# Where gate and up stand in a slot, and when weights are decoded and turned, in phase B of a two-layer FFN kernel

## What was changed

In phase B, `gate_up` moves from the end of a slot to a place before the last two chunks of `down`; ScalarE and VectorE do its silu and product in the middle of the same slot and its split in the next. Decode steps go by a rate per slot (one less after the turn of a down unit), and a unit is turned at the end of the first slot before which all its steps are done. `wt`, the turned gate or up unit, has two buffers, and the ring of lines has four places where it had five. `evac_ga` comes at the end of ScalarE's slot. In phase A the order of the work stays.

```diff
-    RING = COMBOS - 2
+    RING = COMBOS - 3
...
-    FIRST = [2, 0, 0, 0, 0, 0]
-    SPANS = [14, 16, 16, 15, 15, 0]
...
-    TURN_AT = {-1: PHASE_A_UNITS}
-    for g, units in enumerate(BY_GROUP):
-        for i in range(len(units)):
-            TURN_AT[NT * g + FIRST[g] + i * SPANS[g] // len(units)] = len(UNITS) + i
...
+    RATE = [3.6, 4.35, 4.35, 4.35, 4.4]
+    TURN_AT, STEPS_B = {-1: PHASE_A_UNITS}, []
+    done, spare = STEPS_AT[NT], 0.0
+    for slot in range(NT * (NG - 1)):
+        spare += RATE[slot // NT] - (slot - 1 in TURN_AT and UNITS[TURN_AT[slot - 1]][0] == "d")
+        steps = max(0, min(int(spare), len(STEP) - done))
+        STEPS_B.append(steps)
+        spare, done = spare - steps, done + steps
+        n = max(TURN_AT.values()) + 1
+        if n < NU and DONE[n + 1] <= done - (steps if UNITS[n][0] != "d" else steps):
+            TURN_AT[slot] = n
...
-        wt = sb("wt", [P, DC, P], F32)
+        wt = sb("wt", [P, 2, DC, P], F32)
...
-                wait(act, ga_mm, m)
-                act.activation(wt[:, :, :], ps_t[:, :].rearrange("p (q i) -> p q i", q=DC), ACT.Copy
+                wait(act, ga_mm, m - 1)
+                act.activation(wt[:, m % 2, :, :], ps_t[:, :].rearrange("p (q i) -> p q i", q=DC), ACT.Copy
...
@@ scalar, per slot
-                    works = gate_ups_at((slot - 1) // NT, (slot - 1) % NT // TPB, (slot - 1) % TPB) if slot else []
+                    works = gate_ups_at(g, t // TPB, t % TPB)
                     before = TURN_AT.get(slot - 1)
-                    steps = steps_by(slot) - steps_by(slot - 1)
-                    for work in works:
-                        silu(*work)
+                    steps = STEPS_B[slot]
                     if before is not None:
                         evac_unit(before)
-                    for work in works:
+                    for work in earlier:
                         inter_hi(*work)
                     if 0 < slot <= LAST:
                         evac_out(slot - 1)
                     some_lines(at, steps // 2)
-                    if before is not None and UNITS[before][0] != "d":
+                    for work in works:
+                        silu(*work)
+                    some_lines(at + steps // 2, steps - steps // 2)
+                    if is_gu(before):
                         evac_ga(before)
-                    some_lines(at + steps // 2, steps - steps // 2)
                     at += steps
+                    earlier = works
...
@@ vector, per slot
-                    for work in works:
-                        product(*work)
+                    steps = STEPS_B[slot]
                     some_steps(at, min(steps, 1))
-                    for work in works:
+                    for work in earlier:
                         inter_lo(*work)
                     if before is not None and UNITS[before][0] == "d":
                         low_wd(before)
                     if slot > LAST:
                         sum_out_rows(slot - 1 - LAST)
-                    some_steps(at + 1, steps - 1)
+                    some_steps(at + 1, (steps + 1) // 2 - 1)
+                    for work in works:
+                        product(*work)
+                    some_steps(at + (steps + 1) // 2, steps // 2)
                     at += steps
-            assert at >= STEPS * NU
+                    earlier = works
...
@@ tensor, turn_unit, adapter_ga, and per slot
-                if n > PHASE_A_UNITS and UNITS[n - 1][0] != "d":
-                    pe.wait_ge(ga_evac, GU_NO[n])
+                if n > PHASE_A_UNITS:
+                    wait(pe, ga_evac, GU_NO[n])
...
-                wait(pe, ga_evac, m - 1)
+                wait(pe, ga_evac, m)
...
-                    down(g, t, range(chunks - 1))
-                    if before is not None and UNITS[before][0] != "d":
+                    down(g, t, range(chunks - 2))
+                    for work in gate_ups_at(g, t // TPB, t % TPB):
+                        gate_up(*work)
+                    down(g, t, range(chunks - 2, chunks - 1))
+                    if is_gu(before):
                         adapter_ga(before)
                     down(g, t, range(chunks - 1, chunks))
-                    for work in gate_ups_at(g, t // TPB, t % TPB):
-                        gate_up(*work)
                     if now is not None:
                         turn_unit(now, NT)
```

More of the change, by code:

```diff
@@ L111, in adaln_ffn @@
     assert len(PLACE_A) == PHASE_A_UNITS
-    TURN_AT = {-1: PHASE_A_UNITS}
-    for g, units in enumerate(BY_GROUP):
-        for i in range(len(units)):
-            TURN_AT[NT * g + FIRST[g] + i * SPANS[g] // len(units)] = len(UNITS) + i
+    for units in BY_GROUP:
         UNITS += units
@@ L121, in adaln_ffn, with lines_by @@
     D_NO = [sum(k == "d" for k, _ in UNITS[:n]) for n in range(NU + 1)]
-    CODE_COUNT = [16 * sum(1 + (UNITS[m][1] == TAIL) for m in range(n % 2, n + 1, 2)) for n in range(NU)]
+    CODE_COUNT = [16 * sum((1 + (UNITS[m][1] == TAIL)) for m in range(n % 2, n + 1, 2))
+                  for n in range(NU)]
     UNIT_OF = {unit: n for n, unit in enumerate(UNITS)}
     GROUP_OF = {c: g for g, chunks in enumerate(GROUPS) for c in chunks}
-    STEPS = COMBOS + 1
+    STEP = [(n, op) for n, (kind, _) in enumerate(UNITS) for op in range(1, COMBOS + 2)]
+    DONE = [sum(m < n for m, _ in STEP) for n in range(NU + 1)]
     STEPS_SETUP = 8
+    STEPS_JC = [1] * (DC - 1) + [STEPS_SETUP - DC + 1]
     STEPS_A = [13] * NT
     LEAD = 2
[L130 to L143, removed]
+    def lines_by(steps):
+        if steps >= len(STEP):
+            return NLINES * NU
+        n, op = STEP[steps]
+        return min(NLINES * n + min(op - 1, NLINES) + LEAD, NLINES * NU)
+    STEPS_AT = [STEPS_SETUP + sum(STEPS_A[:t]) for t in range(NT + 1)]
+    RATE = [3.6, 4.35, 4.35, 4.35, 4.4]
[9 more added lines that the diff above has]
+            TURN_AT[slot] = n
+    assert max(TURN_AT.values()) == NU - 1 and done == len(STEP)
+    STEPS_B += [0] * NT
     x_rows = x.rearrange("s c d -> (s c) d")
@@ L157, in adaln_ffn @@
         d_scales = sb("d_scales", [P, DC, DSB], F32)
-        gu_scales = sb("gu_scales", [P, FULL + 1, 2, SB], F32)
+        gu_scales = sb("gu_scales", [P, 2, FULL + 1, SB], F32)
         mask = sb("mask", [P, SAMPLES], F32)
@@ L198, in adaln_ffn @@
         phase_a.close()
-        lb = wt.rearrange("p (n q) r -> p n (q r)", n=NAD)
+        lb = wt[:, 0, :, :]
         lbt_hi, la_hi = bx_hi[:, 0:D], bx_hi[:, D:2 * D]
@@ L399, in _ @@
             for t in range(NT):
-                while NLINES * (n - 1) <= LINES_AT[t] + STEPS_A[t] // 2:
+                while NLINES * (n - 1) <= lines_by(STEPS_AT[t] + STEPS_A[t] // 2):
                     load_codes(n)
@@ L451, in _ @@
             for kind, src in enumerate((gate_scales, up_scales)):
-                pool.dma_start(gu_scales[:, 0:FULL, kind, :],
+                pool.dma_start(gu_scales[:, kind, 0:FULL, :],
                                src[0:FULL * P, :].rearrange("(c p) b -> p c b", p=P)).then_inc(gu_scales_in, 16)
-                pool.dma_start(gu_scales[kind * REM:(kind + 1) * REM, FULL, 0, :], src[FULL * P:HID, :]
+                pool.dma_start(gu_scales[kind * REM:(kind + 1) * REM, 0, FULL, :], src[FULL * P:HID, :]
                                ).then_inc(gu_scales_in, 16)
@@ L559, in line @@
                     act.wait_ge(codes_in[n % 2], CODE_COUNT[n])
-                    wait(act, turned, n - 2)
+                    if n >= 3:
+                        act.wait_ge(turned, n - 2)
                     slope, offset, _ = BASE
@@ L569, in some_lines @@
             def some_lines(first, count):
-                for j in range(first, first + count):
+                for j in range(lines_by(first), lines_by(first + count)):
                     line(j // NLINES, j % NLINES)
@@ L629, in _ @@
                            ps_t[:, :].rearrange("j (q p) -> j q p", q=DC), ACT.Copy).then_inc(setup_evac, 1)
-            some_lines(0, 2)
-            at = 2
+            for j in range(lines_by(0)):
+                line(0, j)
+            at = 0
             for jc in range(DC):
-                some_lines(at, 1)
-                at += 1
+                some_lines(at, STEPS_JC[jc])
+                at += STEPS_JC[jc]
                 if jc == DC - 1:
@@ L643, in _ @@
                                    ).then_inc(setup_evac, 1)
-            assert at == LINES_AT[0]
+            assert at == STEPS_SETUP
             for t in range(NT):
@@ L696, in _ @@
             inter_hi(0, 0, 2)
+            earlier = []
             for g in range(NG):
                 for t in range(NT):
-                    b, s = t // TPB, t % TPB
                     slot = NT * g + t
-                    works = gate_ups_at((slot - 1) // NT, (slot - 1) % NT // TPB, (slot - 1) % TPB) if slot else []
+                    works = gate_ups_at(g, t // TPB, t % TPB)
                     before = TURN_AT.get(slot - 1)
```

(35 more changed lines are left out.)

## The computation

```python
W = cond_w[cond_id];  y = einsum('bct,bcd->bdt', x, W)                  # layer 0, channel mix
x = x + y @ W0.T + bias + sum_n lora(y, A_n, B_n) * 2 * lora_weights[n]
z = (x @ B[adapter_id].T) @ A[adapter_id].T                            # layer 1, rank 16
Wg, Wu, Wd = (NF4[codes] * scales per block of 64)                     # I = 2752, H = 1024
x = x + (silu(z @ Wg.T) * (z @ Wu.T)) @ Wd.T
```

## Baseline

| | |
|---|---|
| time, median of 3 | 1037.56 us (1037.39 to 1039.44) |
| the profiled execution | 1037.4 us, span 1035.5 us |
| TensorE busy | 1005.8 us, 97% |
| VectorE busy | 841.6 us, 81% |
| ScalarE busy | 793.5 us, 77% |
| GpSimd busy | 223.2 us, 22% |
| granted TensorE clock | 1.00 |
| chain of waits that ended last | TensorE 84%, VectorE 9%, ScalarE 3%, issue 2% |

### Profiler output for the unedited kernel

One profiled execution on the slowest core, in us unless ns is written; L12 is line 12 of the kernel. 1 busy time (PEld: TensorE's weight loads), 2 busy tenths in 40 slices (PEclk: granted clock), 3 DMA queues, 4 the chain that ended last, 5 costly groups with the idle time before them and its releaser, 6 DMA issues.

```text
span 1035.5 us, 14607 instructions
## 1 busy us (share of the span) xinstructions
PE 1005.8 (97%) x5368; PEld 858.6 (83%) x5368; DVE 841.6 (81%) x834; ACT 793.5 (77%) x946; POOL 223.2 (22%) x269
## 2 busy tenths in 40 slices
PE   4999999999999899999999999999999999999998
PEld 3898898998898777788888888888888888888886
DVE  3999999989999889978887788887887879784344
ACT  4788887888888779888888888888887878884120
POOL 4014434324322301120111111111122112112000
PEclk9999999999999999999999999999999999999999
DMA  9844455446432436755654645655464545565666
GB/s 249 245 119 127 113 138 124 104 139 149 104 104 62 82 61 122 132 100 115 118 106 82 114 95 98 121 102 103 82 122 87 103 96 109 95 102 143 162 223 225
DMA packets 65397, 126.27 MB, mean 122 GB/s; under 512 B 6544, under 2 KB 38816, under 8 KB 65328
## 3 DMA queue, kind: packets, MB, share of 16 engines
q0 software_dynamic: 15200, 51.41, 31.9%
q1 hardware_dynamic: 48800, 72.88, 23.1%
q10 hardware_dynamic: 1328, 1.05, 0.3%
HBM read 66.61 MB, written 67.11 MB: 129 GB/s over the span
## 4 chain that ended last, share of the span: by engine, by line
PE 84%; DVE 9%; ACT 3%; issue 2%; DMA 1%; ACTq 0%; DVEq 0%
PE ps_z L1074 21%; PE ps_y L1074 21%; PE ps_z L948 13%; PE ps_gu L1053 11%; PE ps_t L982 5%; DVE val L735 4%; PE ps_t L990 3%; PE ps_gu L990 3%; DVE val L737 3%; PE ps_y L935 2%; PE ps_gu L965 2%; ACT ring L566 1%; PE ps_t L957 1%; DMA la<-in_L_ffn_lora_A 1%; DVE val L754 1%
## 5 line engine op out<-in xcount | busy, mean ns | idle before, releaser
L566 ACT ACTIVATE ring<-codes 128x1024 f32<-128x1024 int32 x455 | 452.6, 1051 | 17.9 <-DVE val L735 17.8
L735 DVE TENSOR_TENSOR val<-val,ring 128x1024 f32<-128x1024 f32 x260 | 320.6, 1233 | 36.3 <-ACT ring L566 20.4
L737 DVE SCALAR_TENSOR_TENSOR val<-ring,val 128x1024 f32<-128x1024 f32 x195 | 239.9, 1230 | 39.4 <-ACT ring L566 31.5
L539 POOL DMA_DIRECT2D out<-staged x80 | 68.8, 860 | 315.3 <-ACT staged L685 307.9
L866 DVE TENSOR_TENSOR inter<-ps_gu,inter 128x512 f32<-128x512 f32 x88 | 60.5, 687 | 74.5 <-ACT inter L671 74.5
L671 ACT ACTIVATE inter<-ps_gu 128x512 f32<-128x512 f32 x88 | 52.4, 595 | 71.8 <-PE ps_gu L1053 69.3
L948 PE MATMUL ps_z<-we_hi,y_hi 128*128 128x512 f32 x256 | 104.8, 409 | 0.5 <-DVE y_lo L785 0.5
L948 PE MATMUL ps_z<-we_hi,y_lo 128*128 128x512 f32 x256 | 100.4, 392 | 0.0
L948 PE MATMUL ps_z<-we_lo,y_hi 128*128 128x512 f32 x256 | 99.9, 390 | 0.0
L677 ACT ACTIVATE in_hi<-inter 128x512 fp32r<-128x512 f32 x88 | 55.4, 630 | 48.1 <-DVE inter L866 48.1
L481 POOL TENSOR_TENSOR st_hi<-ga_f,one 128x128 fp32r<-128x128 f32 x42 | 40.7, 968 | 218.1 <-ACT ga_f L606 218.1
(11 more groups left out here) (130 smaller groups left out, 1856.6 us busy)
## 6 DMA issues: line engine op xcount, KB each, us to landing
out<-staged POOLq DMA_DIRECT2D x80, 512.0 KB, 5.4
codes<-in_L_ffn_gate_codes SPq DMA_DIRECT2D x21, 512.0 KB, 4.9
codes<-in_L_ffn_up_codes SPq DMA_DIRECT2D x21, 512.0 KB, 4.2
codes<-in_L_ffn_down_codes SPq DMA_DIRECT2D x21, 512.0 KB, 4.0
xs<-in_x SPq DMA_DIRECT2D x16, 512.0 KB, 4.3
out<-in_L_ffn_bias SPq DMA_DIRECT2D x4, 2048.0 KB, 13.4
out<-xs POOLq DMA_DIRECT2D x16, 512.0 KB, 5.5
ring<-out SPq DMA_DIRECT2D x16, 512.0 KB, 4.6
```

Of the source, the lines that this page charges most:

```text
L539: pool.dma_start(out_rows[t * P:(t + 1) * P, :], staged[:, place, :], accum_op=ALU.add).then_inc(acc_out[place], 16)
L566: act.activation(ring[:, (k - 1) % RING, :], codes[:, n % 2, :], ACT.Identity, bias=offset, scale=slope).then_inc(lines, 1)
L735: ins = dve.tensor_tensor(v, v, line, pick)
L737: ins = dve.scalar_tensor_tensor(out=v, in0=line, scalar=add, in1=v, op0=ALU.add, op1=pick)
```

## Forecast, written ahead of the run

TensorE was taken to bound phase B, so only its 7.6 us of waits counted: 6.2 us could go at most, about two thirds, 4 us, would. Forecast 1033.6 us, range 1030.5 to 1038.5.

## Timing with the edit

New time over old: 0.9893, so faster.

The changed kernel took 1027.31 us (median of 4 runs, 1026.88 to 1027.37) against 1038.26 us for the kernel before on the same chip: a ratio of 0.9893, 95% interval 0.9876 to 0.9910. The profiled execution took 1027.4 us, with a span of 1025.7 us where the span before was 1035.5 us. The gain is about 11 us where 4 us were forecast.

What follows compares the result with a forecast made beforehand.

Steps and rivals of the forecast that it cites:

- the last group: End of phase B: said to keep its order, a ring of four there costing VectorE little; no gain was named.
- only waits could go: Phase B: the change moves gate and up without altering TensorE's instructions, so it can only remove TensorE's waiting, 7.6 us.
- 7.6 us of waits: TensorE from 364 to 958 us: listed waits of 2.2, 1.7, 1.4, 1.3 and 1.0 us, nearly all in the first group.
- two thirds: Phase B waits: of 6.2 us removable at most, about 4 us counted on, since product waits for silu in mid-slot.
- about as before: First group of phase B: VectorE keeps its load, 3.6 steps per slot.
- the wait before one turn: TensorE in phase B: 1.0 us before a turn should go, with the turn a slot later.
- the 1.4 us for the first late down unit: TensorE's wait on that unit's low part: 1.4 us, said to belong to the change of phases and stay.
- The side that could have made it slower: Phase A or first group: shorter ring and mid-slot waits put VectorE or ScalarE behind; about 1041 us, slower chance 0.16.

## Review

### Why the prediction was wrong: it had the place right, and the size and two places not

**What happened, outright.** The kernel took 1027.31 us for 1038.26, about 11 us less, where 4 us were forecast. TensorE bounds phase B, and in its first group, where slots have three chunks and most last 5.4 to 6.2 us, it waited for late work of ScalarE and VectorE. The new place of gate and up in a slot and the new schedule of decode steps and turns took these waits away: beyond what its instructions take back to back, TensorE lost 9.6 us in those 16 slots before and 1.2 us after. Another 1.9 us went in the last group and 1.2 us in the fourth; between the phases 1.6 us were given back. The sum is 9.8 us, the difference of the spans of the two profiled executions (1035.5 and 1025.7 us; that of the kernel before was the fastest of its four).

**Right: only waits could go, and most of them stood in the first group.** TensorE's busy time did not change (1005.8 and 1005.1 us), and its steady stretch has 60.00 of 60.00 us busy in both traces.

**Wrong: 7.6 us of waits were taken as their cost.** The prediction added up the idle time that the profile lists for TensorE from 364 to 958 us. This is the term of the sum that was mis-sized. The list of waits counts time between the modelled end of one matmul and the start of the next. A row is 0.39 us long, but matmuls start 0.227 us apart, so a wait hides 0.16 us under the last row and stretches the next ones. The seven waits listed in phase B at 7.5 us lost 9.9 us by the slots (1.41 for 1.13, 1.73 for 1.34, 2.10 for 1.69), and smaller ones, 0.5 us in one slot, are not in the list at all. Time is made of the 0.227 us from start to start, not of the 0.39 us of a row. The Trainium skill, "TensorE: Matmul & The Clock Gate", sections "Single matmul latency" and "Back-to-back issue gap", gives (398 + N)/2.4, an estimate of 379 ns, for one bf16 matmul of 512 columns and about 216 ns for its isolated gap; the rows here, 390 and 227 ns, are near both. Its 131 ns for a sustained stream of weight loads and matmuls is not what this trace shows.

**Wrong: two thirds would go.** The prediction took 6.2 us of the waits as what could go at most, and two thirds of it, 4 us, as what would. In slots 1 to 15, which lost 7.89 us before, 0.62 us were left, and no more than 0.13 us in a slot, as much as is left over in slots where TensorE never idles. The prediction held that VectorE's load in the first group stays "about as before", and from 388 to 412 us it does (22.48 and 22.62 us busy of 24). But the old schedule put 24 decode steps into the first six slots and the new one 19; at 1.23 us a step that is 6 us of VectorE's time moved out of the slots in which it was late. In slots 1 to 15 the order inside a slot and the schedule each take about half: with the new order on the old schedule the kernel took 1028.19 us (0.9920 of the time before) and slots 1 to 15 lost 3.65 us; with the new schedule and the old order it took 1031.52 us (0.9955) and they lost 3.40; both together 0.62, neither 7.89. In the whole time the order has the larger part, 8.9 us for 5.6 us of the schedule alone (against 1037.09 us), because it takes the last group's loss too. The order stops ScalarE from standing idle for VectorE's product ahead of the output eviction: with the order alone no wait on that eviction was left, but 2.2 us for the product. The even flow has VectorE in time for the product: with the schedule alone 0.4 us of waits for it were left, but 1.1 us on the eviction.

**Missed: the later turn is what the even flow stands on.** The prediction gave it 1.0 us, the wait before one turn. With turns a slot earlier the changed kernel took 1040.39 us, 1.0032 of the time before, with 9.1 us of waits at nine turns. Later turns alone on the kernel before made it slower (1040.59 us, 1.0035); its steps were already planned to end 0.8 of a slot ahead.

**Missed: the last group.** It was said to keep its order and was given nothing in the sum, though `gate_up` moves there as well, and its waits lay behind the stretch that was read, which ended at 958 us. It lost 0.62 us in every fourth slot, where the sum that frees the output buffer stood behind the work of a `gate_up` at the end of the slot. All 1.9 us went in each of the four kernels with `gate_up` in mid-slot, and 1.8 to 1.9 us stayed in each of the four without.

**Wrong: the 1.4 us for the first late down unit would stay.** These are the wait for its low part in the first slot. `gate_up` moved in front of that wait and filled it: 0.2 us were left, and slot 0 lost 0.55 us for 1.73.

**The side that could have made it slower** was sought in the shorter ring and mid-slot waits in every slot. In the changed kernel mid-slot waits did not come. With the ring back at five and one buffer of turned weights the time was the same (0.9892 and 0.9893 of the time before), and so was the lost time of slots 1 to 94. What did come was one loss that the prediction does not have: TensorE idled 3.04 us in one piece between the phases, and ran the next 3.4 us at half the clock.

**Open.** Whether the ring of four makes that fall of the clock. Counted from the first product of its first tile, phase A took 1.3 us less in the three traces with a ring of four (311.9 to 312.0 for 313.2 to 313.4 us), and in all three the clock fell in the pass; but it fell in one of the five with a ring of five as well. The mean clock of the timed executions points the same way: it was under 1.00 in all 20 with a ring of four and in 28 of 60 with a ring of five. It does not say where in the span the clock fell, and in the changed kernel's trace it was 0.50 also from 17.65 to 24.48 us, in the setup. The timed runs do not resolve the 1.4 us that would be left of the loss. A kernel with two buffers and a ring of five was not tried, nor the even flow on the old distance of 0.8 of a slot.

### What to carry to other kernels

Size a wait of a pipelined engine by the starts of its instructions, against how far apart they stand when nothing waits, and do it slot by slot to the very end of the kernel; a list of waits counts only the time between rows and drops the small ones. Where an engine of 80 to 95% load feeds the bounding one, count its work per slot, not per group: six slots of four steps next to slots of two made waits that the mean load did not show. Spreading the work and asking for its result later belong together: later turns on the old steps made the kernel slower than before (1.0035), and so did even steps with each unit turned in the slot of its last step (1.0032).

### What the runs showed of the hardware that was not expected

In the changed kernel, between the phases, the granted clock fell to 0.50 (1.2 GHz) for 3.4 us after idle stretches of 0.81 and 3.04 us, and matmuls of 512 columns started 0.43 us apart for 0.227. In the kernel before, stretches of 1.93 and 1.64 us stood in the same place and the clock stayed at 1.00:

```profile
354.34 0.50 PE L1053 MATMUL ps_gu<-bx_hi,st_hi 128*128 128x512 f32 x1 [1.93 <-ACT ga_f L606]
...
357.65 1.06 PE L957 MATMUL ps_t<-ident,xs 128*128 128x128 f32 x8 [1.64 <-DVE wd_early_lo L779]
```

A wait between two phases can so cost about 1.6 us more than itself: from the end of the second wait to the `gate_up` behind the 16 adapter rows TensorE took 5.57 us, and 4.01 us in the kernel before. What decides it is not shown. With later turns alone the clock fell at 355.65 us, 1.1 us after an idle stretch of 1.93 us had ended and before the next one, and stayed at 0.50 for 6.8 us; after a stretch of the same 1.93 us in the kernel before it stayed at 1.00.
